# A graph layer with scatter-add: the two edge groups of a pair in adjacent units instead of alternating with tiles

### Which function is being tuned?

```python
aggr = segment_sum(edge_attr_256, dst, num_segments=50000)
collected = concatenate([x, aggr], axis=-1)
h = relu(collected @ W1 + b1)
h = relu(h @ W2 + b2)
out = layernorm(x + h @ W3 + b3)
```

### What does the change do?

The order of the units changes for groups 1 to 24. Before, a pair's units were odd group, tile, tile, even group, tile; after, they are odd group, even group, tile, tile, tile. VectorE makes all four masks of the even group, and its target rows (`own_rows`), in the unit ahead of the odd group; before, the fourth mask and the target rows came in the odd group's own unit. Nothing else is changed: the amount of work, the buffers and the distances of the other steps from the odd group's unit stay.

```diff
     rest = KEPT
-    for n in range(1, GROUPS + 1):
-        units.append(("group", n))
-        for _ in range(1 + n % 2):
+    for n in range(1, GROUPS, 2):
+        units += [("group", n), ("group", n + 1)]
+        for _ in range(3):
             units.append(("tile", rest))
             rest += 1
     units += [("tile", c) for c in range(rest, TILES)]
@@
                     if ahead == 1:
-                        same_of(group + 1, range(SUB - 1))
-                    if ahead == 0:
-                        same_of(group + 1, range(SUB - 1, SUB))
+                        same_of(group + 1, range(SUB))
                         own_rows(group + 1)
```

### What did one profiled run look like?

The page is one execution under the profiler, slowest core; times in us unless marked ns, Lnnn a source line. Parts: engine busy times, 40 slices in busy tenths (PEclk is TensorE's granted clock), DMA queues, the critical chain, the costliest instruction groups (busy, mean ns, idle before and its releaser), DMA issues.

```text
span 1234.2 us, 25021 instructions
## 1 busy us (share of the span) xinstructions
PE 1180.4 (96%) x8552; PEld 1109.3 (90%) x8552; DVE 942.3 (76%) x1795; ACT 758.6 (61%) x1197; POOL 490.9 (40%) x252
## 2 busy tenths in 40 slices
PE   9999998999999999996999999999999999999985
PEld 9999998899898998995999999999998889999975
DVE  5666666754565645533899999999999999999995
ACT  2222222353453534543888888888888888888866
POOL 1000000055454545442233433433346776776761
PEclk9999998999999999998999999999999999999998
DMA  8999999798998989796466566565677787787863
GB/s 281 396 402 409 397 412 368 238 243 216 224 241 208 259 200 226 182 240 225 171 243 267 217 249 248 238 250 226 241 293 319 306 323 323 308 328 316 314 196 116
DMA packets 92194, 334.94 MB, mean 271 GB/s; under 512 B 9818, under 2 KB 36334, under 8 KB 63598
## 3 DMA queue, kind: packets, MB, share of 16 engines
q1 hardware_dynamic: 78058, 321.37, 69.3%
q0 software_dynamic: 14080, 12.82, 8.4%
HBM read 196.00 MB, written 138.15 MB: 271 GB/s over the span
## 4 chain that ended last, share of the span: by engine, by line
PE 84%; DVE 7%; issue 5%; DMA 2%; ACT 2%; SPq 1%; DVEq 0%; ACTq 0%; POOL 0%; POOLq 0%
PE acc L981 44%; PE acc L1038 20%; PE vT L934 12%; PE vT L959 5%; PE vT L953 2%; DVE v_lo L726 1%; DMA xin<-in_x_dram 1%; DVE v_lo L723 1%; DVE e_lo L754 1%; DVE cross L764 1%; DVE y L880 1%; ACT v_hi L629 1%; DVE stats L899 1%; DMA zin<-z_table 1%; ACT y L689 1%
## 5 line engine op out<-in xcount | busy, mean ns | idle before, releaser
L610 POOL TENSOR_TENSOR xin<-xin,bias 128x1024 f32<-128x1024 f32 (+1 forms) x98 | 234.3, 2404 | 333.5 <-DMA xin<-in_x_dram 333.5
L589 POOL DMA_INDIRECT z_table<-y,own_i x98 | 154.9, 1581 | 381.3 <-issue 277.5
L726 DVE TENSOR_TENSOR v_lo<-vT,v_hi 128x1024 fp32r<-128x1024 f32 (+2 forms) x123 | 149.5, 1216 | 174.0 <-ACT v_hi L629 173.1
L629 ACT CAST v_hi<-vT 128x1024 fp32r<-128x1024 f32 (+2 forms) x123 | 124.3, 1010 | 247.1 <-PE vT L934 162.5
L689 ACT ACTIVATE y<-y,minus_mean,rstd 128x256 f32<-128x256 f32 (+1 forms) x392 | 203.4, 601 | 7.4 <-DVE minus_mean L890 7.4
L677 ACT ACTIVATE h_hi<-acc,bias 128x512 fp32r<-128x512 f32 (+1 forms) x196 | 134.9, 688 | 106.4 <-PE acc L1038 101.0
L981 PE MATMUL acc<-hi_w,h_hi 128*128 128x256 f32 (+1 forms) x784 | 164.5, 291 | 1.4 <-DVE y L880 1.4
L981 PE MATMUL acc<-hi_w1x,v_hi 128*128 128x256 f32 (+1 forms) x784 | 164.4, 291 | 1.4 <-DVE v_lo L726 1.4
L981 PE MATMUL acc<-lo_w1x,v_hi 128*128 128x256 f32 (+1 forms) x784 | 158.7, 284 | 0.0
L981 PE MATMUL acc<-hi_w1x,v_lo 128*128 128x256 f32 (+1 forms) x784 | 158.3, 283 | 0.0
L981 PE MATMUL acc<-hi_w,h_lo 128*128 128x256 f32 (+1 forms) x784 | 156.8, 281 | 0.0
(11 more groups left out here) (81 smaller groups left out, 2249.9 us busy)
## 6 DMA issues: line engine op xcount, KB each, us to landing
xin<-in_x_dram SPq DMA_DIRECT2D x75, 1024.0 KB
out_dram<-y SPq DMA_DIRECT2D x48, 1024.0 KB, 3.8
zin<-z_table SPq DMA_DIRECT2D x47, 1024.0 KB, 4.8
z_table<-zout SPq DMA_DIRECT2D x28, 1024.0 KB, 10.1
z_table<-fresh SPq DMA_DIRECT2D x25, 896.0 KB, 11.7
xin<-in_x_dram SPq DMA_DIRECT2D x80, 256.0 KB
z_rest<-zout SPq DMA_DIRECT2D x80, 256.0 KB, 4.7
zout<-z_rest SPq DMA_DIRECT2D x20, 1024.0 KB, 6.7
```

The costliest lines, as they stand in the source:

```text
L589: nc.gpsimd.indirect_dma_start(out=table[:, :], in_=sums_of(n)[0:P, j, :], in_offset=None, out_offset=bass.IndirectOffsetOnAxis(ap=own_i[0 ...
L610: nc.gpsimd.tensor_tensor(xin[0:P, half, t, :, :], xin[0:P, half, t, :, :], bias3[0:P, :].unsqueeze(1).to_broadcast([P, SUB, D]), ALU.add) ...
L629: nc.scalar.copy(to, of).then_inc(high, 1)
L726: nc.vector.tensor_tensor(to, of, hi, ALU.subtract).then_inc(split, 1)
```

### How long did it take before?

| what | value |
|---|---|
| median of 3 runs | 1239.35 us (1235.85 to 1240.28) |
| profiled execution, its own time | 1236.03 us |
| its span | 1234.2 us |
| PE busy | 1180.4 us, 96% |
| PEld busy | 1109.3 us, 90% |
| DVE busy | 942.3 us, 76% |
| ACT busy | 758.6 us, 61% |
| POOL busy | 490.9 us, 40% |
| mean granted clock of TensorE | 0.985 |
| PE's share of the chain that ended last | 84% |

### Did it help?

The edit cost 1.7% of the run time.

The changed kernel took 1259.53 us in the median of 4 runs (1250.63 to 1262.18), the kernel before 1237.6 us in the median of 4 (1231.78 to 1240.28). The medians lie 21.9 us apart. The ratio, taken over all these executions and not from the two medians, is 1.0171, with a 95% interval of 1.0105 to 1.0237: the kernel is slower, and whether by less or more than 2 per cent these runs leave open. The profiled execution took 1262.18 us.

The account below looks back on a forecast made before the run. TensorE was taken to bound the kernel while the 24 full edge groups run. 1239.35 us plus 23 us of new waits and 9 us of lower clock gave about 1271 us, range 1260 to 1283.

Parts of the forecast that it names:

- the new wait: In each of 12 pairs TensorE stands at the even group's merge until VectorE's fourth mask is ready; 23 us in all.
- the clock: After about half of the 12 new waits the granted clock sags, some 1.6 us lost each; another 9 to 10 us.
- The size of one wait: TensorE's standstill ahead of each even group's merge: about 1.9 us in each of 12 pairs.
- The chain from the low part's start to the fourth mask's end: VectorE's odd-group low part starts at 441.86, the even group's fourth mask ends at 445.1; 3.26 us forecast.
- The handover: From the fourth mask's end on VectorE, 445.1, to the even merge's start on TensorE, 445.4: 0.25 us.
- the old waits: TensorE's six waits of 2.2 us, one ahead of each wide group, for masks between groups, stay: 13.2 us.
- The sum without this term: Case in which the new waits come without any sag of the granted clock: 1262 us.
- its likeliest case: Whole kernel: 12 new waits, with a sag of the granted clock after about half of them; about 1271 us.
- the time it started from: Time of the kernel before, to which the forecast losses were added: 1239.35 us.

### Why the prediction had the new wait right and the clock wrong

The main cause is this: with the even group directly behind the odd one, TensorE's next operand after the rows of the tile ahead of the pair is the even group's merge (the product with 0/1 masks that sums edges of equal target), and VectorE has its fourth mask ready too late for it, since the masks are made behind the low part of the odd group's operand. TensorE stood still for 1.58 us in each of the 12 pairs, and its next operand began 1.74 us late, 20.9 us in all; the median rose by 21.9 us, from 1237.6 to 1259.53 us. With the masks moved ahead of that low part, in the changed order, the twelve waits were gone, and the kernel took 1239.3 us against 1234.37 us, a ratio of 1.0012 with an interval of 0.9979 to 1.0045 that holds 1 (19 later runs of the kernel before, whose median is 3.2 us below that of the first four). With one redundant mask more in the row, the waits grew by 0.68 us each, the length of a mask, and the time to 1281.42 us.

Point by point:

- **The new wait was forecast, and came.** The prediction read from the trace before that the fourth mask would end behind the tile's rows, in every pair, and that nothing later would give the time back. All twelve waits are there, in pairs with a wide group and in pairs without, and the medians lie about as far apart as the delays add up to: 21.9 us against 20.9 us.
- **The size of one wait was a little too large.** The forecast was 1.9 us for one and 23 us for all; 1.74 and 20.9 us were measured. The chain from the low part's start to the fourth mask's end was right, 3.26 us forecast and 240.51 - 237.27 = 3.24 us measured. The handover was not: 0.25 us had been taken from the old waits for the cross masks (in the trace before, the read of the last one ends at 432.47 us and the merge starts at 432.73), and here TensorE started 0.10 us after the read of the last mask.
- **The clock was the step that failed.** The prediction added 9 to 10 us, as half of the new waits were to bring a low clock, like some of the old ones. None of the twelve did. The only addition was one low-clock stretch more behind an old wait, four of six in place of three of six, about 1.7 us in the profiled run. The error was to take a rate from standstills of 2.2 us and use it for standstills that came out at 1.6 us: when one redundant mask lengthened the same twelve waits to 2.26 us, seven were followed by the lower clock. The sum without this term, 1262 us, stood in the prediction as a case; its likeliest case, 1271 us, was 11.5 us too high, and the range from 1260 us up missed the measured time by half a microsecond. Of the 11.5 us about 8 are the clock, 2 the length of the waits, and 2 the time it started from: 1239.35 us, the median of three runs, where four gave 1237.6 us.
- **The old waits stayed, as forecast**: 13.2 us in six, before and after.
- **The order of the units has no cost of its own that was measured.** The run with the masks ahead of the low part has the same five-unit pattern, with groups side by side and three tiles in a row, and is not distinguishable from the kernel before; its interval would leave room for 5.6 us at most. Nor has the earlier fourth mask a cost in the old order: with that alone the kernel took 1238.93 us against 1234.37 us, ratio 1.002, interval 0.9996 to 1.0043.

The profiled run grew by 26.2 us, 4 us more than the median. Beside the delays and the clock in the group stage, the clock was low for longer around the start of phase 2 in that run (windows of 2 us lose 6.8 us of full clock there, against 3.4 us in the profile of before, in part while TensorE waits). With these 3.4 us more, the delays (20.9 us) and the clock of the group stage (1.7 us) come to 26.0 us at most. The profiles of the three experiments show the same 6.8 us, among them two kernels without the new waits, so that it can't be put down to the new waits; what sets it was not pursued. The medians, 21.9 us apart, are met without it by 20.9 and 1.7 us, but single runs of the kernel before alone scatter from 1231.78 to 1240.28 us.

### What carries over to other kernels?

When two consumers move closer together, look at where the second one's inputs stand in the producer's queue: here four masks stood behind an operation that itself waited for the first consumer, though they didn't need its result, and moving them ahead of it took away all of the loss that could be measured. Price a new wait as the late start of the next instruction, times its count, and take the cost of a lower clock only from standstills of about the same length. A wait that the profile files under "issue" can still be a wait for another engine: compare its end with the ends of the producer's instructions.

### What did the hardware show beside?

After twelve standstills of 1.58 us TensorE went on at 1.00 of its clock; after twelve of 2.26 us, at the same merges, it fell to the lower level seven times, and after the six old standstills of 2.0 to 2.3 us, three to five times in a run. Each fall cost about 1.7 us, three quarters of a standstill of 2.26 us: 0.68 us more of waiting in each pair added 8.2 us of waits in sum, but the median rose by 21.9 us, from 1259.53 to 1281.42 us, and eight more falls, 13.7 us, make the difference. What decides between falling and not falling at 2.26 us is left open.

The Trainium skill ("TensorE: Matmul & The Clock Gate", HAM oscillation — how this bites in real kernels) describes a matmul kernel in which every wait for a DMA, of about 3 to 5 us, makes the next batch of matmuls start at the lower clock. The standstills here are shorter, and the trace agrees only in part: it shows a fall after 7 of the 12 longer ones, and after none of the 12 shorter ones.
